# DLRM tower on one core: grams summed in PSUM by three narrow matmuls, read once by two engines

## The diff under test

The gram of four samples becomes three accumulating matmuls of 128 columns into one 128-column region of PSUM: high x high, high x low, low x high. Eight of these regions make a unit, four units a chunk. ScalarE copies the upper two of the four partition blocks of a unit to `d_feat` and VectorE the lower two, each with all eight regions in one instruction. `full` and the two adds into it are gone: VectorE transposes `d_feat` twice (27 blocks and again the first 13) into a wide tile, from which ScalarE takes the diagonals. `d_feat` no longer shares memory with what the diagonals are read from. On all three engines the units take the place of the quads in the order of each chunk, the group to be turned moves ahead of the wide matmuls, and the last chunk has another order.

```diff
-LAST_GROUPS = {1: 1, 3: 2, 6: 3}
 STAGE = 4
+FOLD = 2 * Q
+FOLDS = P // (FOLD * Q)
...
-        AW = (NF + SHIFTS) * NF
-        arena = sb("arena", [P, max(AW + NF * FP, STAGE * H1)])
+        AW = NF * FP
+        arena = sb("arena", [P, AW + (NF + SHIFTS) * FP])
         w_stage = arena[:, 0:STAGE * H1].rearrange("p (s n) -> p s n", s=STAGE)
         d_feat = arena[:, 0:NF * FP].rearrange("p (g t) -> p g t", t=FP)
-        full = arena[:, 0:AW].rearrange("p (g f) -> p g f", f=NF)
-        d_samp = arena[:, AW:AW + NF * FP].rearrange("p (g f) -> p g f", f=FP)
+        d_wide = arena[:, AW:AW + (NF + SHIFTS) * FP].rearrange("p (g f) -> p g f", f=FP)
...
+        gram_folded = [g[:, :, :, :].rearrange("p i h b -> p (i h) b") for g in gram]
...
-            def grams(m, par, q):
-
-                if isinstance(m, int) and m == 0 and par == 0 and q < 2:
+            def folded_grams(par, c, u):
+                if isinstance(c, int) and c == 0 and u < 2:
                     pe.wait_ge(cleared, 1)
                 else:
-                    pe.wait_ge(gram_read, (m * 2 + par) * QUADS + q - 1)
-                for i in range(Q):
-                    s = (q * Q + i) * Q
-                    mm = nc.tensor.matmul(gram[q % 2][:, i, :, :], xs[par][:, 0, s:s + Q, :],
-                                          xs[par][:, :, s:s + Q, :], start=True, stop=True)
-                mm.then_inc(gram_done, 1)
+                    pe.wait_ge(folded_act, c * FOLDS + u - 1)
+                    pe.wait_ge(folded_dve, c * FOLDS + u - 1)
+                for i in range(FOLD):
+                    s = (u * FOLD + i) * Q
+                    to, xh, xl = gram_folded[u % 2][:, i, :], xs[par][:, 0, s:s + Q, :], xs[par][:, 1, s:s + Q, :]
+                    nc.tensor.matmul(to, xh, xh, start=True, stop=False)
+                    nc.tensor.matmul(to, xh, xl, start=False, stop=False)
+                    mm = nc.tensor.matmul(to, xl, xh, start=False, stop=True)
+                mm.then_inc(folded_done, 1)
...
-            def chunk(m, par, first=False, last=False):
-
+            def chunk(m, par, first=False):
                 c = 2 * m + par
                 pm, pp = before(m, par)
                 for g in range(NG):
                     fs = features(g)
                     if g == 0 and not first:
                         turn_h1(c - 2)
-                    if g < QUADS // 2:
-                        grams(pm, pp, 2 * g)
-                    ahead = (m, par, g + 1) if g + 1 < NG else (m, 1, 0) if par == 0 else (m + 1, 0, 0)
-                    part = len(fs) - 2
-                    if g >= QUADS // 2:
-                        turn_group(*ahead)
-                    fc1(m, par, fs[:part], first)
-                    if g == 6:
-                        fc1_pairs(pm, pp, c - 1)
-                    if g < QUADS // 2:
-                        turn_group(*ahead)
-                    if g < QUADS // 2:
-                        grams(pm, pp, 2 * g + 1)
+                    if g < FOLDS:
+                        folded_grams(pp, c - 1, g)
                     if g == 1 and not first:
                         fc2(c - 2)
+                    turn_group(*((m, par, g + 1) if g + 1 < NG else (m, 1, 0) if par == 0 else (m + 1, 0, 0)))
+                    part = 1 if g == NG - 1 else 2
+                    fc1(m, par, fs[:part], first)
+                    if g == NG - 2:
+                        turn_pairs(pm, pp, c - 1)
+                    if g == NG - 1:
+                        fc1_pairs(pm, pp, c - 1)
                     fc1(m, par, fs[part:], first)
-                    if g == 5:
-                        turn_pairs(pm, pp, c - 1)
...
-                for q in range(QUADS):
-                    grams(m, 0, q)
-                    fc1(m, 1, [q])
-                    if q in LAST_GROUPS:
-                        turn_group(m, 1, LAST_GROUPS[q])
-                    if q == 2:
-                        fc2(c - 2)
-                fc1(m, 1, [8, 9])
+                folded_grams(0, c - 1, 0)
+                turn_group(m, 1, 1)
+                fc1(m, 1, [0, 1])
+                folded_grams(0, c - 1, 1)
+                fc2(c - 2)
+                turn_group(m, 1, 2)
+                fc1(m, 1, [2, 3])
+                folded_grams(0, c - 1, 2)
+                turn_group(m, 1, 3)
+                fc1(m, 1, [4, 5])
+                folded_grams(0, c - 1, 3)
+                fc1(m, 1, [6])
                 turn_group(m, 1, 4)
-                fc1(m, 1, [10, 11, 12])
+                fc1(m, 1, [7, 8, 9, 10, 11])
                 turn_pairs(m, 0, c - 1)
-                fc1(m, 1, [13])
+                fc1(m, 1, [12])
                 turn_group(m, 1, 5)
+                fc1(m, 1, [13, 14])
                 fc1_pairs(m, 0, c - 1)
-                fc1(m, 1, [14])
+                turn_group(m, 1, 6)
+                fc1(m, 1, [15])
                 turn_h1(c - 1)
-                turn_group(m, 1, 6)
-                fc1(m, 1, [15, 16])
+                fc1(m, 1, [16, 17])
                 pe.wait_ge(x_low, NC * NG)
-                for q in range(QUADS):
-                    grams(m, 1, q)
-                    if q == 1:
-                        fc2(c - 1)
-                    elif q:
-                        fc1(m, 1, [15 + q])
-                fc1(m, 1, range(15 + QUADS, NF))
+                folded_grams(1, c, 0)
+                fc1(m, 1, [18])
+                folded_grams(1, c, 1)
+                fc2(c - 1)
+                folded_grams(1, c, 2)
+                folded_grams(1, c, 3)
+                fc1(m, 1, range(19, NF))
                 turn_pairs(m, 1, c)
                 fc1_pairs(m, 1, c)
                 turn_h1(c)
...
-            def half_high(c, q):
-                act.wait_ge(gram_done, c * QUADS + q + 1)
-                if q == 0:
+            def folded_copy(c, u):
+                act.wait_ge(folded_done, c * FOLDS + u + 1)
+                if u == 0:
                     if isinstance(c, int) and c == 0:
                         act.wait_ge(w_low, NT)
                     else:
                         act.wait_ge(pack_done, c)
-                for j in range(Q):
+                for j in range(Q // 2):
                     a = FP * j
-                    d = d_feat[a:a + FP, :, q * Q:(q + 1) * Q].rearrange("p g t -> p t g")
-                    nc.scalar.mul(d, gram[q % 2][a:a + FP, :, 0, a:a + NF], 0.5).then_inc(gram_half, 1)
+                    d = d_feat[a:a + FP, :, u * FOLD:(u + 1) * FOLD].rearrange("p g t -> p t g")
+                    cp = nc.scalar.copy(d, gram_folded[u % 2][a:a + FP, :, a:a + NF])
+                cp.then_inc(folded_act, 1)
 
             def pack(c):
-                act.wait_ge(full_done, 2 * (c + 1))
+                act.wait_ge(wide_turned, 2 * (c + 1))
                 if not (isinstance(c, int) and c == 0):
                     act.wait_ge(pair_turned, c)
-                diagonals = bass.AP(full.tensor, full.offset + NF, [list(full.ap[0]), [NF, SHIFTS], [NF + 1, NF]])
+                diagonals = bass.AP(d_wide.tensor, d_wide.offset + FP, [list(d_wide.ap[0]), [FP, SHIFTS], [FP + 1, NF]])
                 nc.scalar.copy(packed[:, 0:NPAIR].rearrange("p (k f) -> p k f", f=NF), diagonals).then_inc(pack_done, 1)
...
-            def add_low(c, q):
-
-                for j in range(Q):
+            def folded_copy(c, u):
+                dve.wait_ge(folded_done, c * FOLDS + u + 1)
+                if u == 0:
+                    if isinstance(c, int) and c == 0:
+                        dve.wait_ge(w_low, NT)
+                    else:
+                        dve.wait_ge(pack_done, c)
+                for j in range(Q // 2, Q):
                     a = FP * j
-                    dve.wait_ge(gram_half, c * (QUADS * Q) + q * Q + j + 1)
-                    d = d_feat[a:a + FP, :, q * Q:(q + 1) * Q].rearrange("p g t -> p t g")
-                    ins = nc.vector.tensor_tensor(d, gram[q % 2][a:a + FP, :, 1, a:a + NF], d, ALU.add)
-                ins.then_inc(gram_read, 1)
-
-            def fill_full(c):
-                dve.wait_ge(gram_read, (c + 1) * QUADS)
+                    d = d_feat[a:a + FP, :, u * FOLD:(u + 1) * FOLD].rearrange("p g t -> p t g")
+                    cp = nc.vector.tensor_copy(d, gram_folded[u % 2][a:a + FP, :, a:a + NF])
+                cp.then_inc(folded_dve, 1)
+
+            def turn_wide(c):
+                dve.wait_ge(folded_act, (c + 1) * FOLDS)
+                dve.wait_ge(folded_dve, (c + 1) * FOLDS)
                 if not (isinstance(c, int) and c == 0):
                     dve.wait_ge(h2_done, c)
                     dve.wait_ge(y_done, c)
-                nc.vector.transpose(d_samp.rearrange("p g f -> p (g f)"), d_feat.rearrange("p g t -> p (g t)")).then_inc(d_turned, 1)
-                dve.wait_ge(d_turned, c + 1)
                 for a, n in ((0, NF), (NF, SHIFTS)):
-                    nc.vector.tensor_tensor(full[:, a:a + n, :], d_samp[:, 0:n, 0:NF],
```

(61 more changed lines are left out.)

## The computation

```python
e = jnp.stack([tbl_0[ids[:, 0]], ..., tbl_26[ids[:, 26]]], axis=1)      # (2048, 27, 128)
inter = jnp.einsum('bfd,bgd->bfg', e, e)[:, triu_i, triu_j]             # 351 pairs, k=1
h = jnp.concatenate([e.reshape(2048, -1), inter, dense_ctx], axis=1)    # 3823 wide
h = jnp.maximum(h @ W_top1 + b_top1, 0.0)                               # 512
h = jnp.maximum(h @ W_top2 + b_top2, 0.0)                               # 256
y = h @ W_top3
```

## The kernel as it stood

| what | value |
|---|---|
| median of 3 runs | 602.28 us (599.79 to 603.0) |
| profiled execution, span | 601.6 us |
| TensorE matmuls (PE) | 539.5 us busy (90%), 2689 instructions |
| TensorE weight loads (PEld) | 490.3 us busy (82%) |
| VectorE (DVE) | 421.4 us busy (70%), 791 instructions |
| ScalarE (ACT) | 354.6 us busy (59%), 721 instructions |
| GpSimd (POOL), gathers | 424.9 us busy (71%) |
| gram reads, ACT L415 and DVE L512 | 188.1 and 188.0 us, 512 each |
| gram matmuls, PE L254 | 88.2 us, 512 of 294 ns |

### One profiled run, no edit

How to read it: one execution, slowest core, us unless ns; L and a number is a source line. 1 busy time by engine, 2 the same in 40 slices (tenths; PEclk the granted TensorE clock), 3 DMA queues, 4 the chain that set the end, 5 groups by cost and what they waited for, 6 DMA issues and landing times.

```text
span 601.6 us, 9530 instructions
## 1 busy us (share of the span) xinstructions
PE 539.5 (90%) x2689; PEld 490.3 (82%) x2689; DVE 421.4 (70%) x791; ACT 354.6 (59%) x721; POOL 424.9 (71%) x436
## 2 busy tenths in 40 slices
PE   1868989899999989899999989999998989988785
PEld 1657879899898979799898979889897979987673
DVE  5654858768585867868585876768586776859492
ACT  4644737565674747565674746566574756566461
POOL 6877777777777777777777777777777777777100
PEclk9978999999999999999999999999999999999796
DMA  7764222121212122121212221122222112121000
GB/s 215 231 198 109 53 55 53 49 57 52 55 52 54 52 49 55 50 54 52 54 52 50 53 52 52 52 54 52 52 53 51 52 48 54 54 53 53 10 1 1
DMA packets 24529, 37.60 MB, mean 62 GB/s; under 512 B 12864, under 2 KB 13776, under 8 KB 24512
## 3 DMA queue, kind: packets, MB, share of 16 engines
q0 software_dynamic: 13824, 28.34, 17.8%
q1 hardware_dynamic: 10688, 9.05, 5.4%
HBM read 37.35 MB, written 0.01 MB: 62 GB/s over the span
## 4 chain that ended last, share of the span: by engine, by line
PE 55%; DVE 14%; issue 10%; ACT 10%; POOL 8%; DMA 3%; POOLq 0%; DVEq 0%
PE acc L242 12%; PE acc L243 9%; PE acc L244 9%; POOL rows L208 8%; ACT x_split L399 7%; PE gram L254 7%; PE x_turned_bank L227 7%; DVE x_split L496 6%; DVE arena L523 3%; DVE arena L520 3%; DMA rows<-in_tbl_dram,idx 2%; PE acc L277 2%; PE acc L273 2%; PE acc L274 2%; DVE arena L512 2%
## 5 line engine op out<-in xcount | busy, mean ns | idle before, releaser
L208 POOL DMA_INDIRECT rows<-in_tbl_dram,idx x432 | 424.7, 983 | 133.6 <-issue 117.6
L415 ACT ACTIVATE arena<-gram 32x108 f32<-32x108 f32 x512 | 188.1, 367 | 34.0 <-PE gram L254 23.0
L242 PE MATMUL acc<-w_high,x_split 128*128 128x512 f32 x432 | 202.1, 468 | 1.9 <-DVE x_split L496 1.8
L496 DVE TENSOR_TENSOR x_split<-x_turned_bank,x_split 128x512 fp32r<-128x512 f32 (+1 forms) x112 | 129.4, 1156 | 103.2 <-ACT x_split L399 103.1
L512 DVE TENSOR_TENSOR arena<-gram,arena 32x108 f32<-32x108 f32 x512 | 188.0, 367 | 7.6 <-ACT arena L415 1.2
L243 PE MATMUL acc<-w_low,x_split 128*128 128x512 f32 x432 | 174.8, 405 | 0.0
L244 PE MATMUL acc<-w_high,x_split 128*128 128x512 f32 x432 | 173.8, 402 | 0.0
L399 ACT CAST x_split<-x_turned_bank 128x512 fp32r<-128x512 f32 (+1 forms) x112 | 117.4, 1048 | 71.1 <-PE x_turned_bank L227 71.0
L242 PEld LDWEIGHTS acc<-w_high,x_split 128*128 128x128 f32 x432 | 131.6, 305 | 8.0 <-DVE x_split L496 4.6
L243 PEld LDWEIGHTS acc<-w_low,x_split 128*128 128x128 f32 x432 | 134.8, 312 | 0.6
L244 PEld LDWEIGHTS acc<-w_high,x_split 128*128 128x128 f32 x432 | 132.1, 306 | 0.9
(11 more groups left out here) (40 smaller groups left out, 259.9 us busy)
## 6 DMA issues: line engine op xcount, KB each, us to landing
arena<-in_w_dram SPq DMA_DIRECT2D x27, 256.0 KB, 3.6
rows<-in_tbl_dram,idx POOLq DMA_INDIRECT x432, 2.5
packed<-in_dense_ctx_dram SPq DMA_DIRECT2D x64, 2.0 KB
arena<-in_w_tail_dram SPq DMA_DIRECT2D x2, 256.0 KB, 3.8
arena<-in_W_top_dram SPq DMA_DIRECT2D x2, 256.0 KB, 2.8
idx<-in_ids_dram SPq DMA_DIRECT2D x16, 13.5 KB
arena<-in_w_tail_dram SPq DMA_DIRECT2D x1, 224.0 KB, 4.7
b<-in_b_top_dram SPq DMA_DIRECT2D x1, 128.0 KB, 4.4
```

The source lines that it names most:

```text
L208: nc.gpsimd.indirect_dma_start(rows[:, slot, :], None, t[f"tbl_{f}"], bass.IndirectOffsetOnAxis(ap=idx[par][:, f:f + 1], axis=0),).then_in ...
L242: nc.tensor.matmul(acc[par][:, :], xh, w1h[:, f, :], start=f == 0, stop=False)
L415: nc.scalar.mul(d, gram[q % 2][a:a + FP, :, 0, a:a + NF], 0.5).then_inc(gram_half, 1)
L496: nc.vector.tensor_tensor(xs[par][:, 1, :, a:a + n].rearrange("p s f -> p f s"), xt[:, 0:n, :], xs[par][:, 0, :, a:a + n].rearrange("p s f ...
```

## Expected

The prediction took TensorE, busy 90% of the span, to bound the kernel. It summed 602 + 70 (steady chunks) - 14 (end) = 658 us, range 583 to 710, with chances 0.30 faster, 0.06 same, 0.64 slower.

## Measured

The edit cost 9.9% of the run time.

The kernel after takes 661.15 us (660.31 to 661.95) against 601.29 us: ratio 1.0994, 95% interval 1.0959 to 1.1029. It is 10% slower.

The account below looks back on a forecast made before the run.

Parts of the forecast that it names:

- TensorE bounds the steady chunks: Whole kernel: TensorE is busy 90% of the span and in the steady chunks waits only for short stretches.
- A narrow matmul with its load steps at 0.11 us: Gram matmuls: 0.11 us taken as floor of weight load with 128-column matmul, from the transposing of gathered rows.
- 7 us more of TensorE per chunk: Grams of a chunk: 96 x 0.11 = 10.6 us in place of 3.6 us, 7 us more.
- 2 us per chunk won back by the rest of the change: Steady chunks: 1.6 us from waits for split chain and packing, some 0.4 us from four fewer returns to wide matmuls.
- 5.0 us net per chunk: Steady chunks: net 5 us more in each of 14, +70 us.
- 14 us less outside the steady chunks: Last chunk and the one before: both engines reading at once give 14 us less after the added matmuls.
- The forecast's strongest way to a faster kernel: Grams: narrow step 0.06 us, 2 us added per chunk, end saves 18 us, time 584 us; chance of faster 0.30.

## Afterwards

### Why the prediction came out right

The kernel after took 661 us where it took 601 before; 658 us was forecast, 3 us off. So close a hit is partly luck: two errors in the steady chunks cancelled, and the saving outside them came by other means than forecast. **The main cause of the slowdown is the weight load of 1024 added narrow matmuls (64 more per chunk): each full load of 128 fp32r stationary columns holds TensorE for 0.11 us, whether 128 or only 64 columns are streamed against it.** Keeping the old kernel and making its grams by three narrow matmuls cost 84 us (602 to 686 us). Halving the moving columns of two of the three matmuls saved nothing (663 us); halving their stationary columns saved 49 us (612 us).

The steps of the prediction, one by one:

- *TensorE bounds the steady chunks.* Right. The third narrow matmul of each gram alone costs 55 us of the 56 us that 512 x 0.11 us make (661 against 606 us without it). It holds down to about 580 us: with one product of three the kernel takes 579.6 us and TensorE waits 46 us for gathered rows.
- *A narrow matmul with its load steps at 0.11 us, read off the turning of the rows.* Right in its number; 0.11 us is measured. The row used as a stand-in, a matmul that turns gathered rows, was no proof. That the load of stationary columns is the floor was shown by the two halvings. The Trainium skill, "TensorE: Matmul & The Clock Gate", section "LDWEIGHTS (loading the stationary operand)", gives a load a time in proportion to its columns, columns/1.2 in ns; by that 128 columns are 107 ns and 64 are 53 ns, an estimate from the page. By that rule, the traces agree: 0.11 and 0.06 us per step. The section "Back-to-back issue gap" of the same page of the Trainium skill gives about 81 ns for a sustained matmul of 128 columns; the measured step here is 0.11 us, and the measurement decides.
- *7 us more of TensorE per chunk.* Mis-sized: about 6.2 us. The four old gram matmuls of a quad were put at 4 x 0.11 = 0.44 us, but they take about 0.55 us to the start of the next matmul, and 12 narrow ones in their place 1.33 us.
- *2 us per chunk won back by the rest of the change, from waits of TensorE for the split and the packing and from returns from grams to wide matmuls.* This step missed. The other parts of the change win 0.8 us per chunk (40.1 us with the old order and three narrow matmuls, 39.3 us after). The old order with three narrow matmuls took 5.8 us per chunk more than the kernel before, where 6.2 us are counted as added; this 0.4 us is within the spread of the 0.55 us (0.48 to 0.61). The wait of about 0.95 us for the split of the last rows stayed. By luck the two errors offset each other: 5.8 - 0.8 = 5.0 us net per chunk is what was forecast and what was measured (34.3 to 39.3 us).
- *14 us less outside the steady chunks, by both engines reading at once.* Near in its size, wrong in its means. By size: 13 chunk lengths of 5.0 us are 65 us, the spans differ by 58 us, so the start and the end gave 7 us by this count. In the forecast's count, 14 x 5 = 70 us, it is 60 - 70 = -10 us. But the last chunk's grams to its transpose still take 14 us (569.5 to 583.7 us before, 630.3 to 644.6 us after): 96 narrow matmuls now fill the time that the alternating reads took, and TensorE is busy all of the time from 630 to 640 us. There the faster reads paid for the added matmuls and for no more.

That stretch by the timeline of the kernel after. ScalarE and VectorE read each unit at once, but wait between units:

```profile
640.69 1.10 DVE L518 COPY arena<-gram 32x216 f32<-32x216 f32 x2 [1.74 <-PE gram L258]
643.37 1.11 DVE L518 COPY arena<-gram 32x216 f32<-32x216 f32 x2 [1.58 <-PE gram L258]
644.58 1.57 DVE L528 STREAM_TRANSPOSE arena<-arena 128x864 f32<-128x864 f32 x2
```

What the end gave beyond that is mostly TensorE's clock. The granted clock, as a share of full speed, was 0.79 in the last 41 us of the kernel before (first line) and 0.99 in the last 40 us of the kernel after (second line; it stands behind the busy times of the five engines):

```profile
561.00:602.00 41.00, 31.08 (x132) 25.11 (x130) 21.23 (x48) 17.29 (x40) 0.00 (x0) 0.79 0.00 1
...
620.00:660.00 40.00, 34.51 (x214) 31.99 (x213) 14.59 (x25) 11.96 (x18) 0.00 (x0) 0.99 0.01 1
```

In the kernel before, TensorE stood idle for 2.50 us up to 558.25 us, ahead of the turning of the packed pairs, and for 1.02 us up to 560.64 us; from 560 to 566 us its granted clock was 0.50, the lower of its two levels (1.2 GHz). It stood idle again for 2.71 us up to 587.80 us, and from 591 us to the end the clock was 0.50 again. The first of these stretches:

```profile
558.25 0.55 PE L264 MATMUL misc<-ident,packed 128*128 128x128 f32 x3 [2.50 <-ACT packed L422]
...
562.38 0.63 PE L273 MATMUL acc<-w_high,turned_high 128*128 128x512 f32 x1
562.80 0.63 PE L274 MATMUL acc<-w_low,turned_high 128*128 128x512 f32 x1
```

A wide matmul steps there in 0.43 us in place of 0.24. The twelve from 561.38 to 566.54 us take 5.2 us, where 12 x 0.24 us make 2.9. The last stretch, from the first wide matmul on the last pairs to the end, has the same matmuls in both kernels and takes 601.6 - 589.3 = 12.3 us before and 659.9 - 650.4 = 9.5 us after. Together that is some 5 us of the 7, an estimate from these rows; no run changed the clock alone.

The forecast's strongest way to a faster kernel, a narrow step of 0.06 us, is seen only in the first step of each unit of 24 narrow matmuls, and where the stationary operand is half as wide. What the rest of the change is worth by itself: with 32 narrow matmuls per chunk the kernel took 580 us against 599 us before, 3.4% less. Some 25 to 29 us come from it at equal numbers of matmuls (686 against 661 us, 635 against 606 us), about 10 us of them in the steady chunks at three products. Part of the rest is the clock again: the old order with three narrow matmuls was granted 0.85 in its last 44 us. How the rest divides was not tested: neither the last chunk's order alone nor the reads alone was changed.

### What to carry to other kernels

Count weight loads, not streamed columns, when a matmul streams so few columns that the next load takes longer (here, with 128 stationary fp32r columns, 64 and 128 streamed columns stepped at 0.11 us, no faster than 256): cutting a matmul of 256 columns in two cost 35 us over 512 matmuls with no other change. Work taken off engines that are not the limit (139 us of VectorE, 104 us of ScalarE here) is worth only the waits that it ends on the limiting one: here 0.8 us of a chunk of 40 us. When a product can be made from fewer stationary operands, prefer that, even if another engine has to add.

### What the runs showed of the hardware that was not expected

- Streaming 64 columns in place of 128 against a full fp32r load changed nothing (663.4 against 661.2 us), while loading 64 in place of 128 stationary columns brought the step from 0.11 to 0.06 us.
- The price of a load shows between the starts of the loads: 0.11 us from a full load to the next load, 0.06 us from a half one, though a full load is recorded as 0.19 us long. Behind a wide matmul, which steps in 0.24 us, the first narrow matmul steps in 0.06 us and the next ones in 0.11 us.
- Behind idle stretches of 2.50 and 1.02 us TensorE of the kernel before ran at a granted clock of 0.50 from 560 to 566 us, with wide matmuls at 0.43 us a step in place of 0.24; the kernel after, in which that stretch of the order has no such wait, kept 0.99 over its last 40 us.
- Each gather took GpSimd 0.96 us and 0.30 us of issue. With one narrow matmul per gram TensorE waited 46 us for rows and the kernel took 580 us; that this is a limit set by the gathers is an inference, as no run changed them.
